# Dot-product attention passes of a four-layer graph network: a new order of TensorE's work within a step

**Trace summary.** One profiled execution on the slowest core, in us unless ns is written; L12 is line 12 of the kernel. 1 busy time (PEld: TensorE's weight loads), 2 busy tenths in 40 slices (PEclk: granted clock), 3 DMA queues, 4 the chain that ended last, 5 costly groups with the idle time before them and its releaser, 6 DMA issues. The chain is left out here.

```text
span 6030.2 us, 60023 instructions
## 1 busy us (share of the span) xinstructions
PE 3925.0 (65%) x16669; PEld 3009.4 (50%) x16669; DVE 3472.3 (58%) x6694; ACT 1869.0 (31%) x3951; POOL 3024.8 (50%) x3023
## 2 busy tenths in 40 slices
PE   1665566663966666656666768966676689844451
PEld 1564355552435555534555556855555567533331
DVE  8898544446854445475666666556666753222225
ACT  0002422212842222233545544434554433200000
POOL 3686666666774555502455552135555421066661
PEclk9656876776986767778878888988888899967776
DMA  1232244452013333334555663145565532233333
GB/s 43 63 98 52 72 115 117 115 103 52 3 40 95 98 99 97 96 74 144 153 169 164 170 164 97 37 128 169 164 173 170 145 96 79 105 94 92 93 93 48
DMA packets 281670, 630.49 MB, mean 105 GB/s; under 512 B 71500, under 2 KB 126128, under 8 KB 278192
## 3 DMA queue, kind: packets, MB, share of 16 engines
q0 software_dynamic: 159168, 436.21, 28.2%
q1 hardware_dynamic: 122224, 190.89, 10.0%
HBM read 560.35 MB, written 65.91 MB: 104 GB/s over the span
## 5 line engine op out<-in xcount | busy, mean ns | idle before, releaser
L1019 PE MATMUL edge_sums<-edge_rows,edge_hot 128*128 128x272 f32 (+2 forms) x3712 | 1179.8, 479 | 623.4 <-issue 258.2
L952 POOL DMA_INDIRECT edge_rows<-kv_rows,dst_index x928 | 879.8, 948 | 1044.1 <-PE edge_sums L1019 380.8
L1019 PEld LDWEIGHTS edge_sums<-edge_rows,edge_hot 128*128 128x128 f32 x3712 | 866.1, 242 | 876.5 <-issue 571.3
L1029 DVE TENSOR_TENSOR l_acc<-l_acc,edge_sums 128x272 f32 (+2 forms) x928 | 395.2, 426 | 547.3 <-remote 221.7
L952 POOL DMA_INDIRECT begun_rows<-xl_rows,dst_index x464 | 444.2, 957 | 395.5 <-PE edge_sums L1019 202.0
L1098 DVE TENSOR_TENSOR edge_rows<-edge_own_rows,edge_rows 128x1024 f32<-128x1024 f32 x232 | 283.0, 1220 | 544.1 <-DMA table_dst<-front_dst_stage_all 257.4
L952 POOL DMA_INDIRECT edge_rows<-rel_rows,dst_other_index x464 | 439.9, 948 | 307.1 <-issue 128.5
L1283 PE MATMUL edge_own_rows<-dst_x,edge_hot_t 128*128 x1856 | 546.3, 448 | 30.4 <-ACT edge_hot_t L983 21.2
L952 POOL DMA_INDIRECT edge_rows<-rows,src_index x464 | 440.0, 948 | 243.0 <-issue 136.2
L207 POOL DMA_INDIRECT table_src<-src_src_stage_all x333 | 416.1, 1249 | 156.6 <-issue 100.0
L1283 PEld LDWEIGHTS edge_own_rows<-dst_x,edge_hot_t 128*128 128x128 f32 x1856 | 414.4, 230 | 105.0 <-issue 33.6
(11 more groups left out here) (450 smaller groups left out, 7405.8 us busy)
## 6 DMA issues: line engine op xcount, KB each, us to landing
edge_where<-local_dst SPq DMA_DIRECT2D x174, 256.0 KB
dst_rank_keys<-in_dst SPq DMA_DIRECT2D x85, 312.5 KB
rel_rows<-nodes_out SPq DMA_DIRECT2D x25, 1024.0 KB
edge_where<-local_src SPq DMA_DIRECT2D x58, 256.0 KB
edge_rows<-kv_rows,dst_index POOLq DMA_INDIRECT x928
kv_rows<-nodes_out SPq DMA_DIRECT2D x50, 260.0 KB, 2.0
edge_rows<-rows,src_index POOLq DMA_INDIRECT x464
begun_rows<-xl_rows,dst_index POOLq DMA_INDIRECT x464
```

Source lines behind the costliest of these rows:

```text
L952: pool.indirect_dma_start(out=self.rows[:, h * U + b, 0:self.width], out_offset=None, in_=self.source[:, :], in_offset=bass.IndirectOffset ...
L1019: last = nc.tensor.matmul(sums[p % len(sums)][:, 0:width], self.hot[s % 2][:, 2 * (p % 4) + i, :], self.half(s)[:, 2 * (p % 4) + i, first: ...
L1029: nc.vector.tensor_tensor(into, into, sums[p % len(sums)][:, 0:width], ALU.add).then_inc(stored, 1)
```

**Starting point.**

| what | value |
| --- | --- |
| time, median of 3 runs | 6031.58 us |
| the profiled execution's own time | 6032.14 us |
| its span | 6030.2 us |
| TensorE matmul busy | 3925.0 us (65%) |
| VectorE busy | 3472.3 us (58%) |
| GpSimd busy | 3024.8 us (50%) |
| gathers of key and value rows (L952, `kv_rows`), 928 | busy 879.8 us, idle before them 1044.1 us, most of it ended by TensorE's sums L1019 (380.8) |
| multiplications with the keys (L1098), 232 | busy 283.0 us, idle before them 544.1 us |
| `scale` of both kinds of pass (L1318), 174 | busy 48.2 us, idle before them 632.9 us, ended by VectorE's L1154 (629.9) |
| mean granted TensorE clock | 0.781 |

**Reference program.**

```python
for l in range(L):                                       # L = 2
    xn = _layernorm(h, ln1_g[l], ln1_b[l])
    q = (xn @ wq[l] + bq[l]).reshape(n, H, DH)           # H = 8, DH = 32
    k = (xn @ wk[l] + bk[l]).reshape(n, H, DH)
    v = (xn @ wv[l] + bv[l]).reshape(n, H, DH)
    scores = jnp.einsum('ehd,ehd->eh', q[dst], k[src]) * scale
    m = jax.ops.segment_max(scores, dst, num_segments=n)
    ex = jnp.exp(scores - m[dst])
    z = jax.ops.segment_sum(ex, dst, num_segments=n)
    attn = ex / z[dst]
    agg = jax.ops.segment_sum(attn[:, :, None] * v[src], dst, num_segments=n)
    ...                                                  # output projection, FFN, residuals
```

**Patch.** In the TensorE program of the dot-product passes, `step_dot` has a new order. The number of instructions is the same, and the other engines' programs are unchanged.

```diff
                 if chunk(f):
                     expand(4 * f + 1)
-                if chunk(d):
-                    pairs(2 * d + 1, (0, 1))
+                    expand(4 * f + 2)
                 if chunk(c):
                     send(c)
                 if chunk(d):
-                    pairs(2 * d + 1, (2,))
+                    pairs(2 * d + 1, (0, 1))
                 if chunk(f):
-                    expand(4 * f + 2)
+                    expand(4 * f + 3)
                 if chunk(c):
                     spread(c)
                 if chunk(d):
-                    pairs(2 * d + 1, (3,))
+                    pairs(2 * d + 1, (2, 3))
                 if chunk(f):
-                    expand(4 * f + 3)
+                    expand(4 * f + 4)
                 if chunk(c):
                     scale(c)
                     turn_back(c)
-                if chunk(f):
-                    expand(4 * f + 4)
-                if chunk(c):
                     pairs(2 * c, (0, 1, 2, 3))
```

**Predicted.** A loop from the third multiplication to the next gather (11.16 us), not TensorE's busy time, was taken to bound a step; 9 + 24 - 12 = 21 us lost gave about 6050 us, 8 times in 10 between 6012 and 6085.

**Effect.** New time over old: 0.9619, so faster.

The changed kernel takes 5802.93 us (median of 8 runs, 5799.05 to 5811.04) against 6032.28 us before (8 runs). The ratio is 0.9619, 95% interval 0.9609 to 0.963: 3.8% faster, where 6050 us was forecast.

A forecast was written before the change was run, and what follows sets the result against it.

The forecast's parts named there:

- VectorE waits 9.32 us for gathered rows: Ahead of the chunk's third multiplication in a step, VectorE was said to wait 9.32 us for rows gathered by GpSimd.
- The sums and expansions moved ahead of that wait stay in the same burst, with nobody waiting: In TensorE's order ahead of the third multiplication, the moved work was said merely to change order; no engine waits for it.
- A loop bounds the step: from the third multiplication to the gathers behind the weighing, 11.16 us: In a dot-product step, the stretch from VectorE's third multiplication to GpSimd's next gather, 11.16 us, was said to set the pace.
- The last expansion ahead of scale: On TensorE, taking 3.62 us at clock 0.50, it was said to start scale near 3620.2 us, not 3618.55.
- 9 us for copies and weighing 0.15 us late: ScalarE's copies end near 3622.5 us, not 3620.83, using up the slack: about 0.15 us lost per step, 9 us over 58.
- 24 us for a fifth of the steps: Where the full clock doesn't come, two pairs of sums releasing the gather take 4 us, not 2: 12 x 2 = 24 us lost.
- 12 us saved: Where TensorE's full clock comes in spite of the hole ahead of the sums, 46 x 0.25 = 12 us saved.
- The 0.25 us a step: Estimated saving per step where TensorE's full clock no longer rises late, in the sums.

**Why the prediction was wrong.**

The main cause: in a step before, VectorE waited about 9 us for TensorE's signal that the chunk's third expansion was done, and this signal came about 8 us after the matmuls, some 2 us after GpSimd had ended a run of 12 gathers. The change issues this expansion about 3 us after GpSimd's run starts in place of 6, and no multiplication waits for it any more (the addition ahead of it now waits for a signal of the sums); GpSimd's runs became 8 gathers long, so that the signals that are still late come sooner. The idle time of VectorE ahead of the multiplications fell from 544.1 to 121.7 us, and a step from 28.2 to 23.7 us (medians). With the third expansion alone moved ahead, the wait ahead of the third multiplications was gone too (2.4 us left of 468.0, in both passes), and the kernel took 5951.18 us against 6032.7.

- "VectorE waits 9.32 us for gathered rows": this is the step that failed, and all else hung on it. In the step that the prediction read, the last landing on record is that of 3607.47 us; the signal of the expansion came at 3615.10, 8.7 us after its matmuls' recorded end, and the multiplication started at 3615.19. I took the wait for one on rows because its releaser was a DMA. But the name was that of a transfer of another phase, and in the second pass just "remote": the profile did not know, and the kernel's text lists two waits there.
- "The sums and expansions moved ahead of that wait stay in the same burst, with nobody waiting": wrong for the same reason. By the records of its matmuls TensorE had ended the expansion at 3606.40, so I took it as done. What another engine waits for is the signal, which the record of a matmul does not show. The Trainium skill, "Perfetto Trace Analysis", section "Tensor Engine Instruction (MATMUL, LD_WEIGHTS)", states that TensorE's end in a profile is an estimate and that the signal goes out only once PSUM has acknowledged the writes. The trace agrees that they are two events: they lay 0.01 us apart early in a run of gathers and 8 us late in it.
- "A loop bounds the step: from the third multiplication to the gathers behind the weighing, 11.16 us": as a reading of the kernel before it was right (11.16 us is also the median of 46 steady steps). But the gain lies in the other part of the step, from those gathers to the next third multiplication, which the prediction took as fixed: it fell from 17.06 to 10.42 us, while the loop's part grew from 11.16 to 13.26.
- The last expansion ahead of scale, the only term that I let count: 9 us for copies and weighing 0.15 us late, 24 us for a fifth of the steps in which the two pairs of sums behind the weighing run at the low clock, 12 us saved, 21 us in all. With this expansion alone put back the kernel took 5785.42 us, against 5802.93 with the change (ratios to the kernel before 0.9572 to 0.9604 and 0.9609 to 0.963). So it costs about 17.5 us, a flaw within the gain. That this is close to 21 is in part luck. In the changed kernel those two pairs took over 3 us in all of 56 steps, not in a fifth; with the expansion put back they still did so in 36, and in the kernel before in 5. In one changed step the four pairs took 5.85 us, with the granted clock at 0.50 from 4401 to 4405 us. The 0.25 us a step behind the 12 us saved is shown by no run.
- Why the gain is more than that of the parts: the third expansion alone moved gives 81.5 us, since the send and spread products, which stand behind sums, are then caught in the late signals (165.2 and 121.1 us of waits). The sums alone moved give 35 us, since the expansion's signal stays late. Together, with send ahead of the sums, they give 247 us (the last expansion left where it was). Then the signals caught are mainly those of the sums, and GpSimd itself needs one of them for its ninth gather: it stops after 8 gathers, and the late signals come 10 to 12 us after the run's start, no longer 16 to 17. The remaining waits are ahead of VectorE's additions (156 us more than before) and others (about 422 - 156 - 229 = 37 us).

What stays open is the mechanism that holds the signals. That GpSimd's runs decide when most of them come is shown by moving the runs: with TensorE's order untouched, and only a pause put into GpSimd's gathers, the kernel took 5967.18 us against 6032.7; where the run was 8 gathers the third multiplication started 11.5 us after its start in place of 16.3, and where the next run went on longer the wait moved behind that one. Heavy DMA traffic alone does not hold them: in the step of the first pass that the prediction read, the signal came at 3615.10 us, while the DMA engines were busy 0.97 of the time from 3610 to 3614 and 0.99 from 3614 to 3618. Whether it plays a part is not settled; fewer bytes per gather, or other GpSimd work in place of gathers, was not tried.

**What to carry to other kernels.**

Where GpSimd issues indirect DMAs back to back, as here, look up when TensorE's signals arrive, not when its matmuls end, and issue the product that another engine needs first near the start of such a run; put work that nobody waits for late in it. If a wait has a releaser that doesn't belong there ("remote", or a DMA of another phase), list the waits in the kernel's text and find out which came last before you build a sum on it.

**What the runs showed that was not expected.**

TensorE's signals come late in other passes with runs of gathers too. Read from the semaphore records of the kernel before, the first signal after the end of a run came 2.2 us (median) after it for runs of 12 gathers of key and value rows, 2.2 us for runs of 12 in layer 1 and 2.6 us for runs of 8 and of 16 in layer 0. In the last 4 us of layer 0's runs, 45 of TensorE's signals were due by the matmuls' recorded ends and 4 are recorded as arrived. In layer 1's runs of 12 it is less plain: 32 were due and 20 are recorded.

A wait added to the engine that feeds the loop made the kernel 1.1% faster, and one more expansion moved ahead in an idle stretch made it 0.3% slower.
